# Decay exponents of a Mamba block in nine groups of 512 columns instead of twelve of 384

### What does this kernel compute?

```python
xn = layernorm(x)                                   # x: 32 sequences x 512 tokens x 256
# Mamba branch, per sequence
x_in, z = split(xn @ W_in.T)                        # 512 channels each
xc = silu(causal_conv4(x_in) + conv_b)
B, C, dt = split(xc @ W_x.T)                        # 64, 64, 1 (dt through softplus)
A = -exp(A_log)                                     # 64 states
h_t = exp(A * dt_t) * h_{t-1} + x_t (B_t * dt_t)    # scan over 512 tokens
y_t = h_t . C_t
m = ((y + xc * D) * silu(z)) @ W_out.T
# mixture of 8 experts, top one, on the same xn
e = argmax(softmax(xn @ gate_w + gate_b))
out = x + m + xn @ expert_w[e] + expert_b[e]
```

### Which lines change?

The twelve groups (three thirds of the nine maps, times four token blocks, 3 x 128 columns each) become nine. Groups 0 to 3 hold maps 0 to 3 of blocks 0 to 3, groups 4 to 7 hold maps 4 to 7, and group 8 holds map 8 of all four blocks, in eight matmuls of 128 columns. The output product's sixths follow groups 3 to 8 in place of 6 to 11. ScalarE's Exp of a group has 512 columns in place of 384; its two high parts still stand ahead of groups 3 and 5. VectorE's waits follow the new numbering, with one wait more ahead of `tot`.

```diff
-STAGE_B, STAGE_C = 20, 12
+STAGE_B, STAGE_C = 17, 12
...
 def exponents(m, e):
-    third, j = e // KB, e % KB
     if e == 0:
         after(pe, split_ready, m.count(2, 2))
         after(pe, wide_ready, m.count(1, 1))
     ps = stage.begin(m, STAGE, B_EXP + e)
-    w = MAPS // 3 * P
-    for n, d in enumerate((wide_hi, wide_lo)):
-        ins = pe.matmul(ps[:, 0:w], d[:, 2 * j:2 * j + 2, :], smap_r[:, third * w:(third + 1) * w],
-                        start=(n == 0), stop=(n == 1))
+    if e < 2 * KB:
+        some = [(e % KB, slice(0, 4 * P), slice(e // KB * 4 * P, (e // KB + 1) * 4 * P))]
+    else:
+        some = [(j, slice(j * P, (j + 1) * P), slice((MAPS - 1) * P, MAPS * P)) for j in range(KB)]
+    for j, to, maps in some:
+        for n, d in enumerate((wide_hi, wide_lo)):
+            ins = pe.matmul(ps[:, to], d[:, 2 * j:2 * j + 2, :], smap_r[:, maps], start=(n == 0), stop=(n == 1))
     ins.then_inc(stage_full, 1)
...
-for e in range(12):
+for e in range(9):
     if do_ab:
         exponents(m, e)
-    if do_cd and e >= 6:
-        product_out(n, 0, e - 6)
+    if do_cd and e >= 3:
+        product_out(n, 0, e - 3)
...
-t = MAPS // 3
-for e in range(12):
+for e in range(9):
     if do_cd and e in (3, 5):
         gated_high(n, e // 4, 3)
     if do_ab:
-        third, j = e // KB, e % KB
-        staged(m, B_EXP + e, fac[:, third * t:(third + 1) * t, j * P:(j + 1) * P],
-               bank(m, B_EXP + e)[:, 0:t * P].rearrange("p (t n) -> p t n", n=P), ACT.Exp,
+        at = (slice(e // KB * 4, e // KB * 4 + 4), slice(e % KB * P, (e % KB + 1) * P))
+        to = fac[:, at[0], at[1]] if e < 2 * KB else fac[:, MAPS - 1, :].rearrange("p (t n) -> p t n", n=P)
+        staged(m, B_EXP + e, to, bank(m, B_EXP + e)[:, :].rearrange("p (t n) -> p t n", n=P), ACT.Exp,
                scale=a_col[:, 0:1])
...
 def scale_level(m, l):
-    after(dve, stage_copied, m.count(STAGE, B_EXP + (l // (MAPS // 3) + 1) * KB))
+    after(dve, stage_copied, m.count(STAGE, B_EXP + (l // 4 + 1) * KB))
...
 def scale_between(m):
+    after(dve, stage_copied, m.count(STAGE, B_EXP + 9))
     dve.tensor_copy(tot[:, :], pre.rearrange("p (j n) -> p j n", n=P)[:, 1:3, P - 1]).then_inc(kx_step, 1)
```

More of the change, by code:

```diff
@@ L34 @@
 PROJ = 2 * KD + 4 * CD
-STAGE_B, STAGE_C = 20, 12
+STAGE_B, STAGE_C = 17, 12
 STAGE = STAGE_B + STAGE_C
-B_BC, B_LOGIT, B_CT, B_LGT, B_BT, B_EXP, B_RANK = 0, 3, 4, 5, 6, 7, 19
-C_TRA, C_SUF, C_TRB, C_STATE = 20, 24, 25, 29
+B_BC, B_LOGIT, B_CT, B_LGT, B_BT, B_EXP, B_RANK = 0, 3, 4, 5, 6, 7, 16
+C_TRA, C_SUF, C_TRB, C_STATE = 17, 21, 22, 26
 LEV = LEVELS
```

### What does the profiler show before the change?

The page is one execution under the profiler, slowest core; times in us unless marked ns, Lnnn a source line. Parts: engine busy times, 40 slices in busy tenths (PEclk is TensorE's granted clock), DMA queues, the critical chain, the costliest instruction groups (busy, mean ns, idle before and its releaser), DMA issues. The chain is left out here.

```text
span 1626.2 us, 31982 instructions
## 1 busy us (share of the span) xinstructions
PE 1488.7 (92%) x10240; PEld 1226.9 (75%) x10240; DVE 1190.4 (73%) x2774; ACT 716.1 (44%) x1388; POOL 483.3 (30%) x485
## 2 busy tenths in 40 slices
PE   6799999999999999999999998999999997888876
PEld 4578787878787887778787887888878876766654
DVE  6769687968796878787877877787878685445454
ACT  4554545445454545444444545454545441122221
POOL 1211313131313131313131313122222126566565
PEclk9799999999999999999999999999999996989898
DMA  4010303030303030302111111202020106677775
GB/s 149 7 46 4 102 1 105 2 105 1 105 2 106 1 105 1 107 1 73 33 56 51 50 56 45 63 34 72 30 75 24 56 24 191 198 239 251 231 240 167
DMA packets 97745, 130.50 MB, mean 80 GB/s; under 512 B 13005, under 2 KB 84176, under 8 KB 97426
## 3 DMA queue, kind: packets, MB, share of 16 engines
q1 hardware_dynamic: 77874, 75.34, 15.2%
q0 software_dynamic: 19680, 52.79, 9.1%
HBM read 75.31 MB, written 53.81 MB: 79 GB/s over the span
## 5 line engine op out<-in xcount | busy, mean ns | idle before, releaser
L1169 POOL DMA_INDIRECT xs_dram<-xn,pos x128 | 126.6, 989 | 457.6 <-DVE pos L976 423.5
L826 DVE SCALAR_TENSOR_TENSOR xc<-yout,convs,xc 128x511 f32<-128x511 f32 (+2 forms) x192 | 143.8, 749 | 86.2 <-ACT xc L686 81.7
L826 DVE SCALAR_TENSOR_TENSOR xc<-proj,convs,xc 128x511 f32<-128x511 f32 (+2 forms) x192 | 143.8, 749 | 83.2 <-ACT xc L686 78.7
L1226 POOL DMA_INDIRECT out_x<-fac,pos x136 | 135.4, 996 | 88.3 <-DVE fac L1147 51.0
L512 PEld LDWEIGHTS level<-fac 64*128 64x128 f32 x1792 | 112.9, 193 | 54.1 <-issue 54.1
L1155 POOL TENSOR_SCALAR var_eps<-mv 128x8 f32<-128x8 f32 x16 | 7.2, 447 | 467.4 <-DVE mv L800 467.4
L1169 POOL DMA_INDIRECT rs_dram<-res,pos x128 | 122.9, 960 | 51.7 <-issue 37.8
L512 PE MATMUL level<-fac 64*128 64x64 f32 x1792 | 128.5, 284 | 1.6 <-DVE gm L867 1.6
L668 ACT ACTIVATE fac<-stage,a_col 128x384 f32<-128x384 f32 x192 | 109.3, 580 | 39.9 <-PE stage L484 36.9
L446 PE MATMUL stage<-wx,xc 128*128 128x129 f32 x1024 | 120.5, 279 | 2.6 <-ACT xc L693 2.6
L446 PEld LDWEIGHTS stage<-wx,xc 128*128 128x128 f32 x1024 | 117.5, 194 | 4.8 <-issue 3.0
(11 more groups left out here) (182 smaller groups left out, 3771.4 us busy)
## 6 DMA issues: line engine op xcount, KB each, us to landing
xn<-xs_dram SPq DMA_DIRECT2D x136, 128.5 KB, 2.8
fac<-rs_dram SPq DMA_DIRECT2D x136, 128.0 KB, 3.3
xn<-in_x SPq DMA_DIRECT2D x16, 1024.0 KB, 7.8
res<-in_x SPq DMA_DIRECT2D x16, 1024.0 KB, 5.6
out_x<-fac,pos POOLq DMA_INDIRECT x136, 3.2
xs_dram<-xn,pos POOLq DMA_INDIRECT x128
rs_dram<-res,pos POOLq DMA_INDIRECT x128, 2.4
xc<-in_ew SPq DMA_DIRECT2D x1, 2048.0 KB, 11.3
```

What stands on the lines that cost most here:

```text
L826: ins = dve.scalar_tensor_tensor(out_c[:, s:L], unit_bank[u % 4][:, 0:L - s], convs[:, c, DC - 1 - s:DC - s], out_c[:, s:L], ALU.mult, ALU ...
L1169: pool.indirect_dma_start(dst, bass.IndirectOffsetOnAxis(ap=pos[pair.par][:, q:q + 1], axis=0), rows_sb[:, q, :], None).then_inc(sent, 16)
L1226: pool.indirect_dma_start(out[:, :], bass.IndirectOffsetOnAxis(ap=tok_i[r], axis=0), rs_t[r], None, bounds_check=T - 1, oob_is_err=False). ...
```

### How long did it take before?

| | before |
|---|---|
| time, median of 3 | 1621.77 us (1618.98 to 1628.04) |
| profiled execution: its own time | 1627.96 us |
| profiled execution: span | 1626.2 us |
| mean granted TensorE clock | 0.952 |
| PE (TensorE matmul) busy | 1488.7 us, 92% |
| DVE (VectorE) busy | 1190.4 us, 73% |
| ACT (ScalarE) busy | 716.1 us, 44% |
| POOL (GpSimd) busy | 483.3 us, 30% |

### Faster or slower?

Change in run time: +0.95%.

The changed kernel took 1639.28 us, the median of 4 runs (1635.63 to 1643.10), against 1621.12 us for the kernel before on the same chip: ratio 1.0095, 95% interval 1.0072 to 1.0117. Ratios stand here as they are on record; they are estimates and not quotients of the medians, which would give 1.0112 here and differ from the ratios by up to 0.0017. Its profiled execution took 1635.63 us with a span of 1633.8 us, at a mean granted clock of 0.957.

What follows compares the result with a forecast made beforehand. TensorE was taken to bound the kernel where the change acts. A pair would lose about 0.6 us at full clock, about nothing at the lower level; 0.4 us over sixteen pairs gave 6 us, so 1628 us, range 1614 to 1645.

Steps and rivals of the forecast that it cites:

- the waits change little: TensorE's waits in a pair's exponent stretch: claimed to change little; no separate size given.
- TensorE bounds the stretch: Exponent stretch: TensorE busy 76.5 to 77.0 of 80 us; ScalarE's saving counts only where TensorE waits for a bank.
- a narrow fp32r matmul goes at the pace of the plain f32 ones of 129 columns: Map 8's eight matmuls: 0.116 us each, 0.93 us in place of about 0.47 by columns, 0.45 more a pair.
- a narrow matmul would cost twice the plain f32 one: Rival, map 8's matmuls: twice the f32 row, another 0.9 us a pair, 1643 us; no chance of its own given.
- the product would start 0.4 us sooner: First output product, full clock: starts at 645.6 after three Exps, high part and low part, against 646.03 before.
- the forecast put 1.05 us more: Behind the product's start: four groups of 0.48 and one of 0.93 us where five of 0.36 stood.
- the forecast 0.6 at full clock: A pair at full clock: product 0.4 us sooner, 1.05 more behind it, so about 0.6 us lost.
- pairs at the lower clock level would lose about nothing: Pairs at the lower clock: TensorE reaches the product later, the earlier start is worth more; about nothing lost.
- the loss was put at 0.4 us a pair on the mean: Mean over sixteen pairs, full and lower clock together: 0.4 us lost each, 6 us in all.

### Why the time came out on the slow side of the forecast

The forecast was 1628 us in a range of 1614 to 1645, with a change within 0.5% as the likeliest case (chance 0.46) and a larger loss next (0.42); measured were 1639 us (ratio 1.0095), the larger loss. The main cause is that the high part of the last operand tile, which ScalarE makes and the first output product needs by way of VectorE's low part, stands behind three Exps that now have 512 columns, while TensorE comes to the product three groups sooner: it sits idle for 1.48 us in front of it at full clock, and for 19.8 us in all over the fifteen pairs whose exponent stretch has a product, where it did not wait there before. Eight matmuls of 128 columns at the price of broader ones come on top. At full clock the account of a pair closes: nine groups with neither cost took 8.86 us from the first exponent matmul to the rank matmul right behind the stretch, 0.40 less than the twelve groups' 9.26; the narrow matmuls add 0.42 and the placement of the high part 0.66 (0.62 where the narrow matmuls are still there), and the changed kernel took 9.94, 0.68 more than before. Moving the high part one group forward alone brought the ratio to 0.9968, so that the nine groups were quicker than the twelve; taking the narrow matmuls out alone brought it to 1.0007, and both to 0.9954.

- That the waits change little was wrong: the wait ahead of the product is new, 1.1 to 1.5 us in each of the fifteen stretches, while the waits for a bank ahead of it shrank at full clock from 0.73 to 0.28 us.
- That TensorE bounds the stretch, and that what ends it later ends the pair later, held where the stretch moved clearly: at full clock it moved against the kernel before by +0.68, +0.57, +0.44 and -0.40 us (the changed kernel, the kernel before with its high parts two groups later, the kernel before with narrow matmuls for map 8, the changed kernel without both costs), and the ratios were 1.0095, 1.0056, 1.0036 and 0.9954. Between these the order holds but not the sign: at +0.26 us (only the narrow matmuls taken out) the ratio was 1.0007, at about no change (only the high part sooner) 0.9968.
- That a narrow fp32r matmul goes at the pace of the plain f32 ones of 129 columns, 0.116 us, and not by its columns, held: 0.112 us, and 0.42 to 0.44 us a pair in two kernels where 0.45 was forecast. The weight loads beside them start 0.11 us apart too, so they are the likely limit; this was argued and not tried by itself. The Trainium skill, in "TensorE: Matmul & The Clock Gate", section "LDWEIGHTS (loading the stationary operand)", puts a weight load at the number of columns divided by 1.2 in ns, which gives an estimated 107 ns for 128 columns; the trace agrees, with 0.11 us from start to start, while its record of a single load lasts 0.19 us.
- That a narrow matmul would cost twice the plain f32 one, the rival with the longest time (1643 us), did not come about. The 1643 us lie near the measured time, but for another reason.
- That the product would start 0.4 us sooner failed by half: it came 4.31 us after the first exponent matmul where 4.06 was forecast and 4.49 measured before. The chain was the right one (three Exps, high part, low part), but the sum had left out hand-overs: the third Exp waited 0.24 us for its matmuls, the product began 0.10 us behind the low part, and the low part took 0.69 us, 0.07 more than the high part whose time was put in for it. Behind the product's start the forecast put 1.05 us more, and it was 0.86 (5.63 against 4.77 us), made up of 0.06 less for the four wide groups (0.466 us each), 0.04 less for the narrow one (0.89, with the 0.05 us that the matmul behind it starts late) and 0.09 more for the five groups before (1.89). The two misses nearly cancel: 0.68 us in place of the forecast 0.6 at full clock.
- That pairs at the lower clock level would lose about nothing was wrong, and as far as the runs show it is the step that made the forecast too small: the loss was put at 0.4 us a pair on the mean, while pairs at full clock lost 0.68, the five of each trace with about 3.4 us at the lower level 0.90 and the six with most of it, 6.8 us, 0.82; the mean of the fifteen is 0.71. With 3.4 us the product starts hardly sooner than before (5.09 against 5.13 us). With 6.8 us it does (4.4 to 4.8 us against 5.0 to 5.5), but of the 6.8 us 3.8 on the mean now lie behind its start, before 2.9, among matmuls that follow one another without a wait.
- What the full-clock account gives for the kernel is 15 x 0.68 - 0.95 (the first pair, which has no product and gained) = 9.3 us, a ratio of 1.0057; measured were some 15 us by the ratios of two comparisons, 1.0095 and 1.0091, whose intervals begin at 1.0072 and 1.0062. As the time outside the stretches is the same in all traces to 4 us, time at the lower clock level in the stretches is the candidate for the rest. With the high part one group sooner TensorE spent 24 us of the fifteen stretches at that level in place of 58, in the trace of the quickest run, and the time fell by 1.2 to 1.3% where the full-clock account gives 0.6%. Between the kernel before and the changed one the mean granted clock differs by little (0.956 against 0.953 in runs side by side); that is some 10 us more at half speed, at 0.31 us each an estimated 3 us. The trace of the kernel before, with 64 us at the lower level, is of the longest of its runs, so it does not tell what a usual run has. How much of the last 6 us is the clock stays open.

### What carries over to other kernels?

When the grain of one stream in an engine's program changes, other work that is placed by group number in that program moves in time with it: look for the first item that another engine waits for, and place it anew by the time at which its input is ready; here that alone turned a ratio of 1.0095 into 0.9968. A cut that keeps the columns and the number of matmuls can still cost: matmuls of 128 columns, each with a weight load of its own, were paid here as if they had about 256. And a forecast of an effect in a stretch where the clock changes level needs a sum for either level.

### What did the runs show of the hardware that was not expected?

An fp32r matmul of 256 columns starts 0.12 us after the one before it and one of 128 columns 0.11 us, so halving the columns saved less than a tenth. A move of a single ScalarE instruction by one group, which removed 0.62 us of TensorE's 1.48 us wait, went with less than half the time at the lower clock level in the stretches (24 against 58 us, the 24 in the quickest of ten runs), although both kernels do the same matmuls in the same order. The kernel before, with no wait there, had 64 us in its trace, and with the narrow matmuls taken out as well, at the same wait of 0.86 us, it was 47 us, so the length of this wait alone does not tell which level is granted.
